# Perceiver kernel: the sixth and last sublayers rewritten, ternary weights made beside earlier work, three smaller reorderings

## The chip, the core and the metric

The kernel runs on one core of a Trainium2 chip. The time is that of one execution on the device in microseconds (us), the median of several runs. The core's engines have a queue each and run side by side: TensorE (PE in the views; PEld is its load of the stationary operand), VectorE (DVE), ScalarE (ACT), GpSimd (POOL) and SyncE (SP), which here issues the DMAs. An engine works its queue off in order, so a waiting instruction holds up all behind it.

## The reference

Twelve sublayers, each `x = x + f(layernorm(x))`, on x of 16 x 64 tokens and 256 features. The sixth (number 5 in the code) and the last (number 11) are feed-forward blocks with ternary weights and 1024 hidden features:

```python
def _L1_ffn_ref(x, W1, b1, W2, b2):          # number 5
    def bitlinear(x, W, b):
        w_scale = jnp.clip(jnp.mean(jnp.abs(W)), EPS, None)
        Wq = _ste(W, jnp.clip(jnp.round(W / w_scale), -1.0, 1.0) * w_scale)
        x_scale = jnp.clip(jnp.max(jnp.abs(x), axis=-1, keepdims=True), EPS, None)
        xq = _ste(x, jnp.clip(jnp.round(x * (QB / x_scale)), -QB - 1.0, QB) * (x_scale / QB))
        return jnp.einsum('bnd,hd->bnh', xq, Wq) + b
    h = bitlinear(x, W1, b1)
    h = jax.nn.gelu(h, approximate=False)
    return bitlinear(h, W2, b2)

def _L3_ffn_ref(x, w_up, w_down):            # number 11
    def _ternary_linear(x, w):
        alpha = jnp.mean(jnp.abs(w))
        w_t = jnp.sign(w) * (jnp.abs(w) > 0.5 * alpha).astype(w.dtype)
...
        rms = jnp.sqrt(jnp.sum(x * x, axis=-1, keepdims=True)) / jnp.sqrt(jnp.asarray(d, x.dtype))
        x_norm = x / (rms + EPS)
        return jnp.einsum('bsd,fd->bsf', x_norm, w_q)
    h = jax.nn.gelu(_ternary_linear(x, w_up), approximate=False)
    return _ternary_linear(h, w_down)
```

Numbers 4 and 10 contain a selective scan over the 64 tokens of a sequence with 16 states (4 has 256 channels, 10 has 512); number 7 is a gated delta rule with a gate that mixes three branches.

## The kernel before

The 1024 tokens are 8 tiles of 128 partitions. The stream x (`k.x`, x_tok in the views) stays in SBUF; `k.xn` (xn_tok) holds the normalised tokens and is free as scratch between uses, `k.xnT` (xn_feat) their transpose. Each sublayer is a row of blocks; the engines meet at the end of a block, and `clear` resets the semaphores. Weights lie in two buffers (weights in the views), and those of the next sublayer are loaded during the current one.

`normalize` (L131) computes mean and variance, scales each tile and transposes it through PSUM. `token_product` (L2606) multiplies feature-major data by a weight, tile by tile in two PSUM banks, and VectorE takes each tile out.

Sublayer 5 (L2228) first makes integer weights in a block of its own (L2249): sums of absolute values, a matmul with ones that adds them up over the partitions, then three passes over each 128x2048 weight. Then `two_layers` (L2141) pipelines the 8 tiles with three in flight: VectorE quantises a tile of x (L2277 to L2288), TensorE transposes it and forms the hidden tile, VectorE scales it and adds a bias (L2292), ScalarE applies Gelu (L2302), VectorE finds the row maximum and quantises in three passes (L2281 to L2283), TensorE transposes eight blocks and multiplies by the second weight, and VectorE adds the result to x (L2305, L2307). The matmuls are bf16. `link` makes VectorE wait for its own previous instruction.

Sublayer 11 (L2313) has the same form in fp32. Its weights are made by comparison with a threshold (L2348, L2349). Each row of x and of the hidden tile is divided by its root mean square before it is transposed, so ScalarE's squares and roots (L2360 to L2375) stand inside the pipeline. At the end of the program one DMA stores all of x (L3639).

The scan (`selective_scan`, L2776) runs half the tokens at a time. For each of 16 states n and each chunk c of 128 channels (two in sublayer 4, four in 10) ScalarE makes a decay (L2836), GpSimd a drive (L2847), VectorE scans (L2857) and multiplies by a row of C (L2867), and TensorE adds that up with the identity (L2816). The rows B and C of state n are spread over the partitions by TensorE (`spread`, L2809), three states ahead, behind the last accumulation of a state; ScalarE copies the B row to SBUF for GpSimd (`copy_b`, L2828).

In sublayer 7 `alternate` (L3149) deals out the pieces between the `yield`s of three generators, one turn after another, on every engine: `solve` for tile j (its chain of products L3268, L3277, L3280), `apply` for tile j-1 and `mix` for tile j-2 (gate, root, transposition L3355, product L3360, addition to x L3521). The queue order of each engine is the order of these pieces.

## Time and profile before

| | us |
|---|---|
| median of 3 runs | 3095.65 (3093.58 to 3100.72) |
| profiled execution, own time | 3086.22 |
| its span, first to last instruction | 3084.4 |
| PE busy, share of the span | 2160.1 (70%) |
| DVE busy | 2126.4 (69%) |
| ACT busy | 1118.5 (36%) |
| POOL busy | 857.4 (28%) |

The mean granted TensorE clock is 0.835 of full speed. The busy shares are means over twelve different sublayers; no engine is the bound of all, so each stage is read by its own timeline. A timeline row gives the start, the duration, the engine, the line, output<-inputs with shapes, how many instructions are merged, and in brackets how long the engine stood idle before it and what released it.

### The profile page before, as it was taken

The page shows a single profiled execution, that of the slowest core. Times are in us where ns is not written, and L with a number is a line of the kernel's source. Part 1 is how long each engine was busy: PE and PEld are TensorE (multiplying, and loading weights), DVE is VectorE, ACT ScalarE, POOL GpSimd, SP SyncE. Part 2 cuts the span into 40 slices and gives each one's busy share as a digit, 9 for nine tenths or more (in the row PEclk, how much of TensorE's full clock was granted, in tenths as well). Part 3 has the DMA queues.
Part 4 walks back from the last instruction along what each step waited for, and adds up shares of the span by engine and source line. Part 5 has one row for each costly group of instructions (what it writes and reads, how often), then busy time and mean ns, then how long its engine had stood idle before and what let it go on. Part 6 is the DMA issues. An engine that isn't in the chain of part 4 may idle for free. (4 is left out here: it accounts for less than half of the span.)

```text
span 3084.4 us, 42263 instructions
## 1 busy us (share of the span) xinstructions
PE 2160.1 (70%) x15028; PEld 1456.0 (47%) x15028; DVE 2126.4 (69%) x5404; ACT 1118.5 (36%) x2319; POOL 857.4 (28%) x616
## 2 busy tenths in 40 slices
PE   5577767776675789856657468888885776566656
PEld 3455555554453667622125247447774552111144
DVE  4999999999744556558864857754443255999931
ACT  2344333344333244343321246423332344333234
POOL 2223222222130300024410022064320141798800
PEclk9788888888777789976778679989996898798878
DMA  4111111111100054300000023000002000000000
GB/s 167 56 57 65 61 57 58 55 66 55 48 20 30 3 199 168 124 37 0 0 1 9 0 99 105 24 1 1 1 1 70 28 1 28 1 0 0 0 1 14
DMA packets 41657, 131.97 MB, mean 43 GB/s; under 512 B 4336, under 2 KB 10608, under 8 KB 35568
## 3 DMA queue, kind: packets, MB, share of 16 engines
q1 hardware_dynamic: 41456, 129.36, 11.3%
q8 instruction: 118, 1.93, 0.2%
q14 instruction: 83, 0.68, 0.1%
HBM read 82.16 MB, written 47.19 MB: 42 GB/s over the span
## 5 line engine op out<-in xcount | busy, mean ns | idle before, releaser
L2847 POOL TENSOR_TENSOR sub_drive<-sub_delta_u,xn_tok 128x512 f32<-128x512 f32 x192 | 360.3, 1905 | 129.9 <-ACT xn_tok L2828 99.7
L2816 PE MATMUL banks<-sub_state_out,ident 128*128 128x512 f32 x384 | 276.3, 815 | 153.9 <-DVE sub_state_out L2867 152.7
L2857 DVE TENSOR_TENSOR_SCAN sub_state<-sub_decay,sub_drive 128x512 f32<-128x512 f32 x192 | 328.5, 1713 | 44.5 <-ACT sub_decay L2836 35.0
L984 DVE MATCH_REPLACE8 sub_topk_work<-sub_topk_best,sub_topk_work 128x256 f32<-128x256 f32 x896 | 356.6, 410 | 0.0
L977 DVE MAX8 sub_topk_best<-sub_topk_work 128x8 f32<-128x256 f32 x896 | 312.9, 412 | 0.0
L1030 POOL TENSOR_TENSOR sub_probs<-sub_probs,sub_topk_work 128x1024 f32<-128x1024 f32 x32 | 75.5, 2360 | 583.1 <-ACT sub_topk_work L605 583.1
L2816 PEld LDWEIGHTS banks<-sub_state_out,ident 128*128 128x128 f32 x384 | 76.5, 240 | 323.2 <-DVE sub_state_out L2867 321.4
L482 PE MATMUL banks<-fold,sub_own_out 128*128 128x64 f32 x64 | 21.8, 443 | 210.4 <-DVE sub_own_out L655 210.4
L863 PE MATMUL banks<-ctx_feat,weights 128*128 128x256 f32 x512 | 149.4, 445 | 10.8 <-ACT weights L904 10.8
L2836 ACT ACTIVATE sub_decay<-sub_delta,sub_neg_a 128x504 f32 x192 | 128.8, 711 | 59.1 <-DVE sub_state L2857 59.1
L870 PE MATMUL banks<-weights,ctx_feat 128*128 128x512 f32 x256 | 131.9, 642 | 11.3 <-ACT weights L904 11.3
L863 PEld LDWEIGHTS banks<-ctx_feat,weights 128*128 128x128 f32 x512 | 113.6, 228 | 30.1 <-ACT weights L904 11.6
L2867 DVE TENSOR_TENSOR sub_state_out<-sub_state,banks 128x512 f32<-128x512 f32 x192 | 125.6, 656 | 0.0
L904 ACT COPY weights<-banks 128x512 f32<-128x512 f32 x128 | 74.3, 581 | 139.4 <-PE banks L863 80.1
L216 PE MATMUL banks<-ident,xn_tok 128*128 128x128 f32 x224 | 51.0, 421 | 105.1 <-DVE xn_tok L170 105.1
L482 PEld LDWEIGHTS banks<-fold,sub_own_out 128*128 128x128 f32 x64 | 15.8, 307 | 228.7 <-DVE sub_own_out L655 228.7
L2828 ACT COPY xn_tok<-banks 128x512 f32<-128x512 f32 x64 | 37.2, 585 | 211.9 <-PE banks L2809 211.8
L216 PEld LDWEIGHTS banks<-ident,xn_tok 128*128 128x128 f32 x224 | 45.0, 222 | 112.6 <-DVE xn_tok L170 112.1
L2809 PE MATMUL banks<-sub_bc_split,sub_row_pick 96*128 x128 | 54.6, 524 | 60.9 <-PEq L84 58.7
L245 PE MATMUL banks<-xn_feat,weights 128*128 128x512 f32 x160 | 77.8, 648 | 26.1 <-PEq L84 26.1
L1853 DVE RECIPROCAL sub_row_inverse<-banks 128x256 f32<-128x256 f32 x32 | 56.2, 1758 | 56.4 <-PE banks L1798 56.4
L572 ACT ACTIVATE sub_oT<-banks,weights 128x64 f32<-128x64 f32 x32 | 10.0, 313 | 221.9 <-PE banks L482 221.9
(561 smaller groups left out, 5299.1 us busy)
## 6 DMA issues: line engine op xcount, KB each, us to landing
kv<-weights SPq DMA_DIRECT2D x144, 256.0 KB, 2.0
sub_kv_pairs<-kv SPq DMA_DIRECT2D x32, 1024.0 KB, 6.3
kv<-weights SPq DMA_DIRECT2D x16, 512.0 KB, 2.6
sub_kv_pairs<-kv SPq DMA_DIRECT2D x16, 512.0 KB, 3.5
ctx_feat<-in_ctxT SPq DMA_DIRECT2D x1, 4096.0 KB, 15.4
sub_kv_pairs<-kv SPq DMA_DIRECT2D x16, 256.0 KB, 3.8
sub_ctx_rows<-in_ctx SPq DMA_DIRECT2D x1, 4096.0 KB, 15.6
weights<-in_w SPq DMA_DIRECT2D x1, 3771.0 KB, 20.4
```

The lines of the kernel that those rows point to most:

```text
L216: last = nc.tensor.transpose(k.banks[:, CHUNKS * h + c, t * P:(t + 1) * P], k.xn[:, 4 * h + t, c * P:(c + 1) * P], k.ident[:, :])
L245: last = nc.tensor.matmul(k.banks[0:m, n % 4, :], w[:, c, col:col + m], src[:, c, h * BANK:(h + 1) * BANK], start=(c == 0), stop=(c == chu ...
L863: last = nc.tensor.matmul(out, self.wk3[:, c, f:f + P], k.ctxT[:, c, keys], **flags)
L870: last = nc.tensor.matmul(bank, k.ctxT[:, c, part], self.wv3[:, c, n % 2 * BANK:(n % 2 + 1) * BANK], **flags)
L977: step(nc.vector.max(best[:, i, :], src[:, i, :]))
L984: step(nc.vector.match_replace(work[:, g % 2, i, :], best[:, i, :], src[:, i, :], NEG))
L1030: nc.gpsimd.tensor_tensor(a.probs[:, g % 2], a.probs[:, g % 2], work[:, g % 2], ALU.subtract).then_inc(k.sem("picked_ready"), 1)
L2816: nc.tensor.matmul(k.banks[:, c, :], k.ident[:, :], part[:, i % NP, :], start=(n == 0), stop=(n == STATES - 1)).then_inc(k.sem("parts_used ...
L2836: nc.scalar.activation(decay[:, i % NB, :].rearrange("p (b s) -> p b s", s=SEQ)[:, :, 1:], delta[:, c, cols].rearrange("p (b s) -> p b s", ...
L2847: nc.gpsimd.tensor_tensor(drive[:, i % ND, :], du[:, c, cols], brow[:, n % (AHEAD + 1), :], ALU.mult).then_inc(k.sem("drive_ready"), 1)
L2857: nc.vector.tensor_tensor_scan(state[:, i % NS, :], decay[:, i % NB, :], drive[:, i % ND, :], 0.0, ALU.mult, ALU.add).then_inc(k.sem("scan ...
L2867: nc.vector.tensor_tensor(part[:, m % NP, :], state[:, m % NS, :], c_bank(n), ALU.mult).then_inc(k.sem("parts_ready"), 1)
```

## The change

- **Sublayer 5.** `TernaryIntegers` makes the integer weights during the second `token_product` of sublayer 4: ScalarE sums absolute values, TensorE adds them up behind tile 3, VectorE makes each weight in three passes between the tiles. The block keeps all of x's quantised tiles: the scales of four tiles are found at once, ScalarE multiplies by them, and one VectorE pass adds and subtracts the rounding constant. The hidden tile is quantised in the same way, with two buffers, and without the two clipping passes. b2 is added to x once, for all tiles. `normalize` no longer transposes here.
- **Sublayer 11.** `TernaryWeights` does the like beside sublayer 10's `token_product`. The root mean square of x is folded into `normalize` (`twice`, `unit`). The first product has features on partitions, so no transposes are left in the block; the second root mean square is applied to the output. VectorE squares and adds hidden features; TensorE sums these over partitions in eight matmuls of one column. Each tile is stored when it is done.
- **`token_product`** uses four PSUM banks.
- **Scan (sublayers 4 and 10).** `copy_b(n + 1)` moves from ahead of the decays of state n to behind them.
- **Sublayer 7.** The transposition of a mixed tile and what follows it come two turns later, and the root one turn later.

```diff
                     dve.wait_ge(k.sem("std_again"), n + 1)
+                    if unit:
+                        link(nc.vector.tensor_scalar(rate[:, tiles], rate[:, tiles], 1e-8, None, ALU.add))
...
+        if t in (4, 5):
+            i = t - 4
+            link(nc.vector.tensor_scalar(work, self.flat[i], ws[:, 2 + i:3 + i], ROUND, ALU.mult, ALU.add))
+            link(nc.vector.tensor_scalar(work, work, ROUND, 1.0, ALU.subtract, ALU.min))
+            link(nc.vector.tensor_scalar(self.ints[i], work, -1.0, None, ALU.max))
...
+        def scales(dve, link, s, at, src, factor, ready):
+
+            link(nc.vector.tensor_reduce(s[:, 0, at], src, AX_X, ALU.max, apply_absolute_value=True))
+            link(nc.vector.tensor_scalar(s[:, 0, at], s[:, 0, at], 1e-5, None, ALU.max))
+            link(nc.vector.reciprocal(s[:, 1, at], s[:, 0, at]))
+            nc.vector.tensor_scalar(s[:, 1, at], s[:, 1, at], QB, None, ALU.mult).then_inc(k.sem(ready), 1)
+            nc.vector.tensor_scalar(s[:, 2, at], s[:, 0, at], factor, None, ALU.mult).then_inc(k.sem("factor_ready"), 1)
...
+                def x_scaled(h):
+                    act.wait_ge(k.sem("x_inverse"), h + 1)
+                    for t in range(4 * h, 4 * h + 4):
+                        last = nc.scalar.activation(k.xn[:, t, :], k.xn[:, t, :], ACT.Copy, scale=xs[:, 1, t:t + 1])
+                    last.then_inc(k.sem("x_scaled"), 1)
...
+                        act.wait_ge(k.sem("hidden_read"), s + 1)
+                        nc.scalar.activation(hid[:, s % 2, :], hid[:, s % 2, :], ACT.Gelu).then_inc(k.sem("gelu_ready"), 1)
...
+                        act.wait_ge(k.sem("h_inverse"), s + 1)
+                        nc.scalar.activation(hid[:, s % 2, :], hid[:, s % 2, :], ACT.Copy, scale=hs[:, 1, s:s + 1]).then_inc(k.sem("h_scaled"), 1)
...
+                nc.vector.tensor_tensor(k.x[:, :, :], k.x[:, :, :], w["b2"].unsqueeze(1).broadcast_to([P, TILES, D]), ALU.add).then_inc(k.sem("x_biased"), 1)
...
+                        nc.vector.scalar_tensor_tensor(hid[:, s % 2, :], k.banks[:, 2 * (s % 2):2 * (s % 2) + 2, :].rearrange("p h n -> p (h n)"),
+                                                       xs[:, 2, s:s + 1], w["b1"], ALU.mult, ALU.add).then_inc(k.sem("hidden_read"), 1)
...
+                        dve.wait_ge(k.sem("h_scaled"), s)
...
+                        nc.vector.tensor_scalar(hq[:, (s - 1) % 2, :], hid[:, (s - 1) % 2, :], ROUND, ROUND, ALU.add, ALU.subtract).then_inc(k.sem("hq_ready"), 1)
...
+                        nc.vector.scalar_tensor_tensor(k.x[:, t, :], k.banks[:, 5 + t % 2, 0:D], hs[:, 2, t:t + 1], k.x[:, t, :],
+                                                       ALU.mult, ALU.add).then_inc(k.sem("added"), 1)
...
+                        scales(dve, link, hs, slice(s, s + 1), hid[:, s % 2, :], ws[:, 5:6], "h_inverse")
...
+                    for i in range(CHUNKS):
+                        last = nc.tensor.matmul(k.banks[:, n % 4, :], w["w1"][:, i, c * P:(c + 1) * P], k.xnT[:, i, h * BANK:(h + 1) * BANK],
+                                                start=(i == 0), stop=(i == CHUNKS - 1))
...
+                        last = nc.tensor.matmul(k.banks[:, 4 + t % 4, 0:D], hidT[:, c, t * P:(t + 1) * P], w["w2"][:, c, :],
+                                                start=(c == 0), stop=(c == nh - 1))
...
+                            last = nc.tensor.matmul(norms[:, j:j + 1], total[:, j * P:(j + 1) * P], w["ones"][:, 0:1], start=True, stop=True)
...
+                    nc.scalar.activation(hidT[:, c, h * BANK:(h + 1) * BANK], k.banks[:, n % 4, :], ACT.Gelu).then_inc(k.sem("gelu_ready"), 1)
...
+                    link(nc.vector.tensor_tensor(square[:, n % 2, :], hidT[:, c, cols], hidT[:, c, cols], ALU.mult))
...
+                    nc.vector.tensor_tensor(total[:, cols], total[:, cols], square[:, n % 2, :], ALU.add).then_inc(k.sem("total_ready"), 1)
...
+                    nc.vector.scalar_tensor_tensor(k.x[:, t, :], k.banks[:, 4 + t % 4, 0:D], rate[:, t:t + 1], k.x[:, t, :],
+                                                   ALU.mult, ALU.add).then_inc(k.sem("added"), 1)
...
+                for t in range(TILES):
+                    sp.wait_ge(k.sem("added"), t + 1)
+                    k.store_tile(sp, t)
...
-        def quantize(dve, link, src, out, n, s, ready):
-
-            scale, inverse = s[:, 0:1], s[:, 1:2]
-            link(nc.vector.tensor_reduce(scale, src, AX_X, ALU.max, apply_absolute_value=True))
-            link(nc.vector.tensor_scalar(scale, scale, 1e-5, None, ALU.max))
-            link(nc.vector.reciprocal(inverse, scale))
-            link(nc.vector.tensor_scalar(inverse, inverse, QB, None, ALU.mult))
-            link(nc.vector.tensor_scalar(work[:, 0:n], src, inverse, ROUND, ALU.mult, ALU.add))
-            link(nc.vector.tensor_scalar(work[:, 0:n], work[:, 0:n], ROUND, QB, ALU.subtract, ALU.min))
-            nc.vector.tensor_scalar(out, work[:, 0:n], -QB - 1.0, None, ALU.max).then_inc(k.sem(ready), 1)
...
-        def h_act(act, link, j):
...
-            nc.scalar.activation(hid[:, :], k.banks[:, 2:4, :].rearrange("p h n -> p (h n)"), ACT.Gelu).then_inc(k.sem("hidden_read"), 1)
...
-            link(nc.scalar.activation(work[:, HIDDEN:], hid[:, :], ACT.Square, accum_out=s))
-            nc.scalar.activation(s, s, ACT.Sqrt, scale=1.0 / HIDDEN).then_inc(k.sem("h_rms"), 1)
...
             for t in range(TILES):
-                if t >= 2:
-                    pe.wait_ge(k.sem("tile_used"), t - 1)
+                if t >= 4:
+                    pe.wait_ge(k.sem("tile_used"), t - 3)
...
+                if beside and t == 3:
+                    beside.pe(pe)
...
+        if t % 2:
+            link(nc.vector.tensor_scalar(self.work, self.flat[i], th[:, 2 + i:3 + i], None, ALU.is_lt))
+        else:
+            link(nc.vector.scalar_tensor_tensor(self.flat[i], self.flat[i], th[:, i:i + 1], self.work, ALU.is_gt, ALU.subtract))
...
                 for i, (n, c) in enumerate(units):
-                    if c == 0 and n + 1 < STATES:
-                        copy_b(n + 1)
                     if i >= NB:
...
                                          scale=neg_a[:, c, n:n + 1]).then_inc(k.sem("decay_ready"), 1)
+                    if c == chunks - 1 and n + 1 < STATES:
+                        copy_b(n + 1)
...
                     yield
+                    yield
+                    yield
                     wait("out_ready", 1)
                     for c in range(CHUNKS):
...
+                    yield
                     wait("mean_square", 1)
                     nc.scalar.activation(gm[:, :], gm[:, :], ACT.Sqrt).then_inc(k.sem("root"), 1)
+                    yield
                     yield
...
                     yield
+                    yield
+                    yield
                     wait("branch_ready", 1)
                     dst = k.x[:, j, :]
...
+            if layer in (4, 10):
+                k.next_weights, k.next_loaded = views(layer + 1), (loaded, 16 * (i + 2))
...
+            elif layer == 5:
+                how |= dict(turn=False)
+            elif layer == 11:
+                how |= dict(twice=True, unit=True)
...
-                sp.dma_start(dram["out"].rearrange("(t c) s d -> (c s) t d", c=PER_TILE), k.x[:, :, :]).then_inc(stored, 16)
-                sp.wait_ge(stored, 16)
+                sp.wait_ge(stored, 16 * TILES)
```

**ScalarE, first states of sublayer 4's scan.** xn_tok is the copied B row, sub_decay the decay. Before:

```order
L2828 COPY xn_tok<-banks 128x512 [waits rows_spread] x2
L2836 ISA
L2836 ACTIVATE sub_decay<-sub_delta,sub_neg_a 128x8x63
L2836 ISA
L2836 ACTIVATE sub_decay<-sub_delta,sub_neg_a 128x8x63
L2828 COPY xn_tok<-banks 128x512 [waits rows_spread]
L2836 ACTIVATE sub_decay<-sub_delta,sub_neg_a 128x8x63 x2
```

Now:

```order
L2891 COPY xn_tok<-banks 128x512 [waits rows_spread]
L2897 ISA
L2897 ACTIVATE sub_decay<-sub_delta,sub_neg_a 128x8x63
L2897 ISA
L2897 ACTIVATE sub_decay<-sub_delta,sub_neg_a 128x8x63
L2891 COPY xn_tok<-banks 128x512 [waits rows_spread]
L2897 ACTIVATE sub_decay<-sub_delta,sub_neg_a 128x8x63 x2
```

The second copy stands behind the first two decays, and each later copy behind the two decays of the state before instead of ahead of them.

**TensorE, end of a round of sublayer 7.** L3268, L3277 and L3280 (now L3331, L3340, L3343) are the chain of `solve`; sub_mix_out is the mixed tile. Before:

```order
L3268 MATMUL banks<-weights 128x128 x4
L3277 MATMUL banks<-weights,sub_inverseT 128x128 x4
L3280 MATMUL banks<-sub_inverseT,weights 128x128 x4
L3355 MATMUL banks<-ident,sub_mix_out 128x128 x2
L3268 MATMUL banks<-weights 128x128 x4
L3360 MATMUL banks<-weights,sub_mix_outT 128x256 x2
L3280 MATMUL banks<-sub_inverseT,weights 128x128 x4
L3249 MATMUL banks<-ident,sub_delta_q 128x128 x2
```

Now:

```order
L3331 MATMUL banks<-weights 128x128 x4
L3340 MATMUL banks<-weights,sub_inverseT 128x128 x4
L3343 MATMUL banks<-sub_inverseT,weights 128x128 x4
L3331 MATMUL banks<-weights 128x128 x4
L3343 MATMUL banks<-sub_inverseT,weights 128x128 x4
L3420 MATMUL banks<-ident,sub_mix_out 128x128 x2
L3425 MATMUL banks<-weights,sub_mix_outT 128x256 x2
L3312 MATMUL banks<-ident,sub_delta_q 128x128 x2
```

The transposition of the mixed tile stood ahead of the last product of the chain, and the product with sub_mix_outT ahead of its last step; both now stand behind them.

**VectorE, one tile of sublayer 5**, from one bias to the next. Before:

```order
L2277 TENSOR_REDUCE sub_row_scales<-sub_hidden 128x1
L2278 TENSOR_SCALAR sub_row_scales<-sub_row_scales 128x1
L2279 RECIPROCAL sub_row_scales<-sub_row_scales 128x1
L2280 TENSOR_SCALAR sub_row_scales<-sub_row_scales 128x1
L2281 TENSOR_SCALAR sub_quant_work<-sub_hidden,sub_row_scales 128x1024
L2282 TENSOR_SCALAR sub_quant_work<-sub_quant_work 128x1024
L2283 TENSOR_SCALAR sub_hq<-sub_quant_work 128x1024
L2298 TENSOR_TENSOR sub_row_scales<-sub_row_scales,sub_w_scales 128x1
L2305 SCALAR_TENSOR_TENSOR sub_quant_work<-banks,sub_row_scales,weights 128x256
L2307 TENSOR_TENSOR x_tok<-x_tok,sub_quant_work 128x256
L2292 SCALAR_TENSOR_TENSOR sub_hidden<-banks,sub_row_scales,weights 128x1024
```

(ahead of these stand the eight of a tile of x, of the same form). Now:

```order
L2305 SCALAR_TENSOR_TENSOR sub_hidden<-banks,sub_x_scales,weights 128x1024
L2313 TENSOR_SCALAR sub_hq<-sub_hidden 128x1024
L2320 SCALAR_TENSOR_TENSOR x_tok<-banks,sub_h_scales,x_tok 128x256
L2202 TENSOR_REDUCE sub_h_scales<-sub_hidden 128x1
L2203 TENSOR_SCALAR sub_h_scales<-sub_h_scales 128x1
L2204 RECIPROCAL sub_h_scales<-sub_h_scales 128x1
L2205 TENSOR_SCALAR sub_h_scales<-sub_h_scales 128x1
L2206 TENSOR_SCALAR sub_h_scales<-sub_h_scales,weights 128x1
```

Of a tile there remain one rounding pass over the hidden features, one addition to x and the scales; the passes over x are gone from the tile.

## Rows read from the trace of the kernel before

**Rows 1.** Windows: scans (4, 4, 10), two products of 4, blocks 5, 11.

```profile
core 0: us, PE busy (x) PEld busy (x) DVE busy (x) ACT busy (x) POOL busy (x), PEclk, DMA share, GB/s
1378.40:1468.80 90.40, 61.66 (x88) 18.48 (x88) 76.10 (x64) 26.46 (x45) 43.33 (x31) 0.64 0.00 0
1476.40:1563.00 86.60, 55.25 (x87) 16.62 (x88) 76.03 (x64) 26.47 (x45) 43.25 (x31) 0.76 0.00 0
2639.30:2777.10 137.80, 89.95 (x154) 26.17 (x152) 137.74 (x128) 49.20 (x78) 133.83 (x63) 0.87 0.00 0
1605.70:1633.50 27.80, 27.70 (x64) 12.07 (x64) 10.39 (x15) 8.98 (x16) 0.00 (x0) 1.00 0.00 1
1635.40:1663.50 28.10, 27.97 (x128) 24.12 (x128) 3.00 (x8) 0.00 (x0) 0.00 (x0) 1.00 0.00 1
1712.00:1786.90 74.90, 36.13 (x176) 19.15 (x176) 63.30 (x152) 21.98 (x26) 0.00 (x0) 0.64 0.00 0
2970.20:3077.80 107.60, 78.98 (x272) 51.23 (x272) 16.92 (x56) 54.79 (x88) 0.00 (x0) 0.88 0.00 0
```

**Rows 2.** Timeline, scan of sublayer 4: start, duration, what, [idle before].

```profile
1397.07 2.08 PE L2816 MATMUL banks<-sub_state_out,ident 128*128 128x512 f32 x2 [0.76 <-DVE sub_state_out L2867]
...
1399.61 0.58 ACT L2828 COPY xn_tok<-banks 128x512 f32<-128x512 f32 x1 [4.40 <-PE banks L2809]
...
1400.27 1.28 POOL L2847 TENSOR_TENSOR sub_drive<-sub_delta_u,xn_tok 128x512 f32<-128x512 f32 x1 [2.46 <-ACT xn_tok L2828]
1400.84 1.80 DVE L2857 TENSOR_TENSOR_SCAN sub_state<-sub_decay,sub_drive 128x512 f32<-128x512 f32 x1 [1.37 <-ACT sub_decay L2836]
```

**Rows 3.** Timeline, scan of sublayer 10.

```profile
2638.84 31.31 POOL L2847 TENSOR_TENSOR sub_drive<-sub_delta_u,xn_tok 128x512 f32<-128x512 f32 x15
...
2648.12 1.64 DVE L2857 TENSOR_TENSOR_SCAN sub_state<-sub_decay,sub_drive 128x512 f32<-128x512 f32 x1
```

**Rows 4.** Groups, block of sublayer 5: count | busy us, mean ns | idle before.

```profile
L2292 DVE SCALAR_TENSOR_TENSOR sub_hidden<-banks,sub_row_scales,weights 128x1024 f32<-128x1024 f32 x8 | 10.3, 1284 | 3.1 <-PE banks L2178 2.9
L2277 DVE TENSOR_REDUCE sub_row_scales<-sub_hidden 128x1 f32<-128x1024 f32 x8 | 9.8, 1220 | 1.4 <-ACT sub_hidden L2302 1.2
...
L2302 ACT ACTIVATE sub_hidden<-sub_hidden 128x1024 f32<-128x1024 f32 x8 | 8.5, 1057 | 5.2 <-DVE sub_hidden L2292 5.2
...
L2283 DVE TENSOR_SCALAR sub_hq<-sub_quant_work 128x1024 bf16<-128x1024 f32 x8 | 5.6, 694 | 0.3
...
L2279 DVE RECIPROCAL sub_row_scales<-sub_row_scales 128x1 f32<-128x1 f32 x16 | 2.6, 164 | 0.6
```

**Rows 5.** Timeline of VectorE at the start of sublayer 5.

```profile
1697.29 4.48 DVE L2222 TENSOR_REDUCE sub_quant_work<-weights 128x32 f32<-128x2048 f32 x2 [0.82 <-PEq L84]
...
1717.01 1.28 DVE L2292 SCALAR_TENSOR_TENSOR sub_hidden<-banks,sub_row_scales,weights 128x1024 f32<-128x1024 f32 x1 [2.86 <-PE banks L2178]
```

**Rows 6.** Timeline, end of one round of sublayer 7.

```profile
2205.84 0.69 DVE L3457 TENSOR_TENSOR weights<-weights,banks 128x512 f32<-128x512 f32 x1
...
2208.18 0.44 PE L3355 MATMUL banks<-ident,sub_mix_out 128*128 128x128 f32 x2 [2.71 <-DVE sub_mix_out L3516]
...
2210.11 1.91 PE L3360 MATMUL banks<-weights,sub_mix_outT 128*128 128x256 f32 x4
...
2211.81 1.12 PE L3280 MATMUL banks<-sub_inverseT,weights 128*128 128x128 f32 x8
...
2213.87 0.41 PE L3249 MATMUL banks<-ident,sub_delta_q 128*128 128x128 f32 x2 [0.94 <-issue]
```

**Rows 7.** Groups of VectorE while sublayer 11 makes its weights.

```profile
L2349 DVE SCALAR_TENSOR_TENSOR sub_w_tern<-weights,sub_thresholds,sub_work 128x2048 f32<-128x2048 f32 x2 | 4.7, 2351 | 0.1
...
L2348 DVE TENSOR_SCALAR sub_work<-weights,sub_thresholds 128x2048 f32<-128x2048 f32 x2 | 2.6, 1286 | 0.1
```

**Rows 8.** Timeline, last tile of sublayer 10 and the end of the kernel.

```profile
2947.56 0.43 DVE L2886 BATCH_NORM_STATS2 ln_stats<-x_tok 128x6 f32<-128x256 f32 x1
...
3077.29 0.42 DVE L2382 TENSOR_TENSOR x_tok<-x_tok,banks 128x256 f32<-128x256 f32 x1 [8.41 <-PE banks L2170]
```

**Rows 9.** DMA issues, last 16 us: count, KB each, us from issue to landing.

```profile
out_x<-x_tok SPq DMA_DIRECT2D x1, 1024.0 KB, 4.4
```

412 lines of the change are left out of this document (225 added, 187 removed).

## The prediction, made before the changed kernel ran

> **What bounds the kernel now.** The change touches four stages, so I read each by windows first (busy time against length), then the timeline at its edges. In the scan of sublayer 4, 32 scans take 90.4 and 86.6 us, with VectorE busy 76 and TensorE 62 and 55 [rows 1]: no engine is full, so waits set the pace. The 64 scans of the first half of sublayer 10, the same instructions on the same shapes, take 137.8 us with VectorE busy 137.7 [rows 1]: there VectorE is the bound. The reader should see the pace: 2.82 and 2.71 us a scan against 137.8 / 64 = 2.153. The timeline names the wait: the row copy idles 4.40 us for TensorE, the drive behind it 2.46, the scan 1.37 for its decay [rows 2], while GpSimd in sublayer 10 runs 15 drives without a gap [rows 3]. In the block of sublayer 5 VectorE is busy 63.3 of 74.9 us, TensorE 36 at a clock of 0.64 [rows 1]: VectorE with waits for its neighbours [rows 4]. In sublayer 11 TensorE is busy 79.0 of 107.6 [rows 1], with gaps in which it waits for the other engines.
>
> The sum is made against the profiled execution, 3086.2 us; it lies 9.4 below the median of 3095.65, and I add that at the end.
>
> **Scan of sublayer 4.** Now ScalarE's queue has the copy of the next B row ahead of a state's two decays. The copy waits for the spread, which waits behind the last accumulation of the state before; the decays, which need neither, wait with it, and with them the scan, so nothing runs ahead. Behind the change the decays are free, and only the drive hangs on the copy. Does the copy then come in time? From the last scan part of state n-2 the chain is accumulation 2.1 at most (two matmuls take 2.08 [rows 2]), spread 0.5 to 0.85 (estimate: half of 2.08 at the clock of 0.64 is 1.04, at full clock 0.43 by the 27.7 / 64 of [rows 1]), copy 0.58, drive 1.28 [rows 2], up to 2.09 as under load (31.31 / 15 [rows 3]): 4.5 to 5.6 us. The three scans that cover it take 3 x 2.153 = 6.5. It fits, with 0.9 to spare in the worst case. TensorE needs 62 and 55 us a half even at clocks of 0.64 and 0.76 [rows 1], less than 32 x 2.153 = 68.9, so it isn't next. VectorE's own work is: 64 x 2.153 = 137.8 against 177.0. That is -39.2, less 0.8 for the first state, whose second copy now comes behind its decays: **-38.4**. VectorE shows 76.1 busy in a half now, 2.38 a scan [rows 1], more than 2.153; if that stretch is work and not a scan waiting inside itself, the gain is 177.0 - 152.1 = 24.9. I take 2.153, because sublayer 10 keeps it over 64 scans with no gap. In sublayer 10 a state has four units, VectorE has no wait to lose; -0.6 at the starts, if anything.
>
> How do two engines share the memory here? Sublayer 10 shows GpSimd's drive stretched to 2.09 us where it is 1.28 alone, with VectorE full [rows 1 to 3]. The Trainium skill, page "SBUF — State Buffer", section "Who interferes with whom", says that a VectorE instruction with two SBUF inputs contends with a GpSimd instruction that reads SBUF, and that the one that comes second blocks fully. If drive and scan never overlapped, a unit would cost 1.28 + about 1.21 (estimate: a scan reads 2 x 512 elements, and a pass over 1024 takes 1.22 [rows 4]) = 2.49 us, 79.7 a half, and the gain would be 17.4 in place of 38.4. The 2.153 of sublayer 10 contains this contention already, so it decides.
>
> **Sublayer 5.** Its weights start at 1697.29 with 4.48 us of sums [rows 5], and the first bias comes at 1717.01. The sums go to ScalarE and the three passes a weight (0.9 to 1.3 us each, estimate from the 1.29 pass over the same shape [rows 7]) to the second token product of sublayer 4, where VectorE is busy 3.0 of 28.1 us and ScalarE 0 [rows 1]: 7.6 us in 25 of idle time, spread over two tiles of 3.5 us each. Cover: TensorE's 64 matmuls. If they ran over, they would cost at most 1 or 2. The normalisation drops its transposes, -2. So the block starts near 1695.3. Ahead of the first bias stand now two reductions with scales (2 x 2.0), the scaling by ScalarE (1.06 to 1.5), a rounding 0.69 [rows 4], four transposes 0.9, the copy back 1.0, a first matmul group: 8.7 in all, first bias 1704.0 instead of 1717.0.
>
> Per tile now: (1786.9 - 1712) over 8 and a bit, 8.5 us with both quantisations. Then: bias 1.28, reduction 1.22, rounding 0.69 [rows 4], output 0.48 (an addition of the size takes 0.42 [rows 8]), four small steps of 0.16 [rows 4] less overlap 0.55, so 4.2 of work; rounding and output stand between bias and the reduction and cover the Gelu (1.06 [rows 4]), all but 0.1 or 0.2. I take 4.5; TensorE at the half clock, as now, needs about as much (36.1 / 8 = 4.5 [rows 1]), and that sets the lower bound. From 1704.0: 8 x 4.5 = 36.0, and a tail of scaling, rounding, transposes, copy, eight matmuls and output, 6.2: end 1746.2. Against 1786.9 that is **-40.7**, with 35 to 44 as the range (pitch 4.35 to 5.1).
>
> **Sublayer 7.** TensorE's transposition L3355 waits 2.71 us for the mixed tile, while the update that the next chain product needs ended at 2205.84 + 0.69 = 2206.5; that product stands behind it, so it starts 1.8 late, and the product L3360 (1.91) stands ahead of the chain's last step [rows 6]. With both moved behind, the chain product can start at 2206.65 and the next round not at 2213.87 but near 2211.4, once the moved matmuls have run after the last step: -2.5. The six rounds with both a chain and a mixed tile gain it: **-15**. The bounds: 1.3 a round (8), if the moved product only fills the gap ahead of the next round, and 2.8 (17).
>
> **Sublayer 11.** Its weight block on VectorE, 14.1 us from the last normalised tile, goes (sums 4.5 to ScalarE, beside the scan's end). The four passes, 2 x (1.29 + 2.35) = 7.3 us [rows 7], stand behind the last four tiles of the product of sublayer 10, where VectorE idles about 0.84 of every 1.72 us. So that product becomes bound by VectorE: +4.35 on 2947.6 + 0.4 [rows 8]. The normalisation gets six small steps of about 0.2 and a second root: +1.3. So the block starts near 2961.75.
>
> The block itself: 16 units of two matmuls of 512 columns, 27.7 us at full clock as in the feature-major product of sublayer 4, plus 1.7 while the clock is still low; 64 matmuls of 256 columns at 27.97 / 64 = 0.437, 28.0 [rows 1]; eight matmuls of one column, 2.0 (estimate, 0 to 4: the shortest matmul of the rows, 0.22, to twice that each, with waits). Sum 59.4: the last ends at 3021.2, the addition at 3021.9. TensorE's pitch of 1.73 a unit covers the Gelu (a copy of its size takes 0.58 [rows 2]) and VectorE's square and sum (2 x 0.69 [rows 6]). No transpose, no row-wise root is left in the block. Behind the last addition now: 1.9 us to the issue and 4.4 for 1024 KB [rows 8, 9]. Of the eight small stores seven are covered; for the last I take the middle between nothing and these 6.3, 3.1. End 3025.0 against 3084.4: **-59.4**, range 54 to 63.
>
> More banks in the token product: 0, as TensorE is busy 27.97 of 28.1 there [rows 1].
>
> Sum: -38.4 - 0.6 - 40.7 - 15 - 59.4 = -154.1. From 3086.2 that is 2932.1; with the 9.4 back, **2941 us**.
>
> **Rivals.** (1) The scan of sublayer 4 gains in part, 17 to 25 us instead of 39, by engines that block each other, as worked out above: 2955 to 2962. For it: VectorE's 2.38 a scan; against it: sublayer 10. (2) Two of the other terms fall short: TensorE at half clock in blocks 5 and 11 (clock 0.64 now [rows 1]; with a low clock sublayer 11's first product alone would cost up to 27 more), or the rounds of sublayer 7 give 1.3: 15 to 27 short, 2955 to 2968. (3) The change doesn't do what it says: in sublayer 4 the wait for the row moves from the decay to the drive and the pace stays at 2.77: 2941 + 39 = 2980. For it: the drive waits 2.46 for the copy today. Against it: the 4.5 to 5.6 us worked out above. (4) The other side, slower: the row copy, spread and accumulation run one after another for every state (1.9 + 0.85 + 0.58 + 1.28 = 4.6 us each on top of the scans), because the copy now sits behind the decays, which wait for free buffers. In both scans, 64 states, 295 us more: about 3236. It decides from 154 / 64 = 2.4 us a state upwards. Against it: sublayer 10 has four units between two copies, 8.6 us of cover.
>
> **Chances.** Forecast 0.70; (1) 0.13; (2) 0.12; (3) 0.03; (4) 0.01; 0.01 for no change, all gains lost in several places. The forecast's own bounds: the best values of all terms (63 + 44 + 17 and the scan) give 2931 less the smaller ends, say 2926; the range goes up to the end of rival (2), 2968, and leaves out (3) and (4). A measurement of this kernel can tell some 0.2% (6 us) from no change; only (4) is slower, so faster 0.98, same 0.01, slower 0.01.
>
> **What would show it.** Scan of 4: both halves 69 to 71 us, VectorE busy over 95%, the wait for decays gone; GpSimd's drive near 2 us. Wrong, if a drive waits for the copy once in a state, or VectorE shows 2.4 a scan. Block 5: pitch of the bias 4.5, first bias near 9 us behind the last normalised tile; wrong, if the bias waits for TensorE. Rounds of 7: 31.3 us instead of 33.8. Block 11: TensorE without gaps over 2 us, clock 1.00 from the third unit on; VectorE's four passes end about 4 us behind the last matmul of sublayer 10. The whole is wrong, if sublayer 10 moves by more than 2 us either way.

## The result, and the profile after the change

The changed kernel takes 2935.89 us (median of 4 runs, 2931.45 to 2941.63) against 3098.18 for the kernel before beside it (3093.58 to 3104.67): ratio 0.9476, 95% interval 0.9449 to 0.9503. Forecast: 2941, range 2926 to 2968. The profiled execution took 2932.60 us, its span 2930.7; that of before had 3084.4. The spans differ by 153.7 us; the sum had 154.1, which is closer than its terms were. By landmarks in the two timelines (us from the start of the span):

| stage, from landmark to landmark | before | after | difference | forecast |
|---|---|---|---|---|
| up to the first scan of sublayer 4 | 1378.42 | 1377.46 | -1.0 | 0 |
| scans of 4, up to the first L2871 / L2934 behind the second half | 186.60 | 148.91 | -37.7 | -38.4 |
| the products of 4, up to the last tile of the second | 98.43 | 98.38 | -0.1 | 0 |
| from there to the last addition of 5 | 123.00 | 81.37 | -41.6 | -40.7 |
| 6 and 7, up to the last addition of 7 | 574.09 | 562.65 | -11.4 | -15 |
| 8, 9 and the opening of 10 | 278.82 | 279.61 | +0.8 | 0 |
| scans of 10 | 287.23 | 287.84 | +0.6 | -0.6 |
| from there to the end | 157.81 | 94.48 | -63.3 | -59.4 |

Windows over the stretches of [rows 1] (columns as there): the two halves of sublayer 4's scan, the first of sublayer 10's, the second product of 4, blocks 5 and 11.

```profile
core 0: us, PE busy (x) PEld busy (x) DVE busy (x) ACT busy (x) POOL busy (x), PEclk, DMA share, GB/s
1377.46:1447.30 69.84, 46.39 (x87) 13.99 (x88) 69.84 (x64) 26.67 (x45) 64.31 (x31) 0.85 0.00 0
1454.90:1524.80 69.90, 46.64 (x88) 13.72 (x88) 69.80 (x64) 26.75 (x45) 64.59 (x31) 0.85 0.00 0
2548.40:2686.40 138.00, 93.56 (x153) 27.23 (x154) 138.00 (x128) 50.85 (x77) 134.09 (x63) 0.83 0.00 0
1597.00:1625.20 28.20, 27.72 (x129) 23.86 (x128) 11.08 (x17) 3.51 (x4) 0.00 (x0) 1.00 0.00 1
1655.80:1706.60 50.80, 26.09 (x176) 14.99 (x176) 39.42 (x78) 32.54 (x36) 0.00 (x0) 0.80 0.00 1
2870.90:2928.60 57.70, 57.12 (x208) 38.18 (x208) 25.01 (x40) 12.28 (x19) 0.00 (x0) 1.00 0.05 16
```

In the halves of the scan VectorE is never idle, 69.84 us busy of 69.84; it was 76.10 of 90.40. (What its busy time holds beside its own work is asked in experiment 7.) TensorE's granted clock rose from 0.64 and 0.76 to 0.85, and block 11 runs at full clock with TensorE busy 57.12 of 57.70. In the second product of 4 VectorE's busy time went from 3.00 to 11.08 and TensorE's stayed (27.97 to 27.72): the weights are made there at no cost.

The timeline of a state of sublayer 4's scan, after:

```profile
1399.59 1.64 DVE L2920 TENSOR_TENSOR_SCAN sub_state<-sub_decay,sub_drive 128x512 f32<-128x512 f32 x1
...
1399.89 0.59 ACT L2891 COPY xn_tok<-banks 128x512 f32<-128x512 f32 x1 [3.47 <-PE banks L2872]
...
1400.37 1.32 ACT L2897 ACTIVATE sub_decay<-sub_delta,sub_neg_a 128x504 f32 x2
1400.55 16.86 POOL L2910 TENSOR_TENSOR sub_drive<-sub_delta_u,xn_tok 128x512 f32<-128x512 f32 x8 [0.40 <-ACT xn_tok L2891]
1401.15 0.66 DVE L2930 TENSOR_TENSOR sub_state_out<-sub_state,banks 128x512 f32<-128x512 f32 x1
```

In [rows 2] the copy waited 4.40 us, the drive behind it 2.46 and the scan 1.37. The copy still waits for its row (3.47), but the decays of this state are long done, VectorE shows no idle time before scan or multiplication, and GpSimd has one gap of 0.40.

Block 5, from the timeline of VectorE: the start, the first bias, one tile, the end.

```profile
1656.61 1.22 DVE L2202 TENSOR_REDUCE sub_x_scales<-xn_tok 128x4 f32<-128x1024 f32 x1 [0.79 <-PEq L84]
...
1665.17 1.28 DVE L2305 SCALAR_TENSOR_TENSOR sub_hidden<-banks,sub_x_scales,weights 128x1024 f32<-128x1024 f32 x1 [1.93 <-PE banks L2230]
...
1683.19 1.28 DVE L2305 SCALAR_TENSOR_TENSOR sub_hidden<-banks,sub_x_scales,weights 128x1024 f32<-128x1024 f32 x1
1684.38 0.69 DVE L2313 TENSOR_SCALAR sub_hq<-sub_hidden 128x1024 bf16<-128x1024 f32 x1
1684.98 0.48 DVE L2320 SCALAR_TENSOR_TENSOR x_tok<-banks,sub_h_scales,x_tok 128x256 f32<-128x256 f32 x1
1685.59 1.22 DVE L2202 TENSOR_REDUCE sub_h_scales<-sub_hidden 128x1 f32<-128x1024 f32 x1
...
1687.43 1.28 DVE L2305 SCALAR_TENSOR_TENSOR sub_hidden<-banks,sub_x_scales,weights 128x1024 f32<-128x1024 f32 x1
...
1706.12 0.48 DVE L2320 SCALAR_TENSOR_TENSOR x_tok<-banks,sub_h_scales,x_tok 128x256 f32<-128x256 f32 x1 [3.73 <-PE banks L2252]
```

The bias's pitch is 4.24 (1683.19 to 1687.43). The first bias waits 1.93 us for TensorE and the third 0.99; from the third to the eighth VectorE has no gap over 0.13 us: it is the bound.

TensorE and VectorE at the end of one full round of sublayer 7, after:

```profile
2121.33 1.13 PE L3331 MATMUL banks<-weights 128*128 128x128 f32 x8 [1.16 <-issue]
...
2122.41 0.43 DVE L3583 TENSOR_TENSOR sub_mix_out<-sub_mix_out,weights 128x256 f32<-128x256 f32 x1
...
2123.13 1.16 PE L3343 MATMUL banks<-sub_inverseT,weights 128*128 128x128 f32 x8 [0.68 <-ACT weights L3448]
...
2124.13 0.38 PE L3420 MATMUL banks<-ident,sub_mix_out 128*128 128x128 f32 x2
...
2124.97 1.14 PE L3425 MATMUL banks<-weights,sub_mix_outT 128*128 128x256 f32 x4 [0.46 <-ACT sub_mix_outT L3493]
...
2125.94 0.38 PE L3312 MATMUL banks<-ident,sub_delta_q 128*128 128x128 f32 x2
```

The chain's product (2121.33) no longer stands behind the mixed tile (2122.41), and the next round (2125.94) follows it at once. And VectorE beside sublayer 10's product, with the end of the kernel:

```profile
2849.77 0.42 DVE L2947 TENSOR_TENSOR x_tok<-x_tok,banks 128x256 f32<-128x256 f32 x1 [0.84 <-PE banks L2633]
...
2850.82 1.28 DVE L2688 TENSOR_SCALAR xn_tok<-weights,sub_thresholds 128x2048 f32<-128x2048 f32 x1
2852.14 0.42 DVE L2947 TENSOR_TENSOR x_tok<-x_tok,banks 128x256 f32<-128x256 f32 x1
...
2852.94 2.34 DVE L2690 SCALAR_TENSOR_TENSOR weights<-weights,sub_thresholds,xn_tok 128x2048 f32<-128x2048 f32 x1
...
2856.11 1.27 DVE L2688 TENSOR_SCALAR xn_tok<-weights,sub_thresholds 128x2048 f32<-128x2048 f32 x1
...
2858.21 2.33 DVE L2690 SCALAR_TENSOR_TENSOR weights<-weights,sub_thresholds,xn_tok 128x2048 f32<-128x2048 f32 x1
2860.58 0.42 DVE L2947 TENSOR_TENSOR x_tok<-x_tok,banks 128x256 f32<-128x256 f32 x1
...
2928.08 0.48 DVE L2393 SCALAR_TENSOR_TENSOR x_tok<-banks,sub_hidden_rate,x_tok 128x256 f32<-128x256 f32 x1 [2.97 <-PE banks L2357]
```

VectorE idles 0.84 before tile 3 and not at all from there to the last tile, so the four passes do set the end of this product, as forecast. TensorE in block 11, its first product and the eight sums of one column:

```profile
2870.92 27.70 PE L2349 MATMUL banks<-xn_feat,weights 128*128 128x512 f32 x64 [1.66 <-PEq L84]
...
2901.92 1.84 PE L2363 MATMUL banks<-weights,sub_square_total 128*128 128x1 f32 x16
```

### The profile page after: what moved, and what is told of

Same layout as the page of the kernel before. It is cut to its first block and busy times, and to the rows that moved or that the text cites. A ratio compares the mean times of both kernels' runs of the same rounds, so it can differ in the third digit from the quotient of the medians.

```text
span 2930.7 us, 41836 instructions
## 1 busy us (share of the span) xinstructions
PE 2090.6 (71%) x14948; PEld 1418.4 (48%) x14948; DVE 2089.2 (71%) x5311; ACT 1097.8 (37%) x2265; POOL 900.1 (31%) x616
## 3 DMA queue, kind: packets, MB, share of 16 engines
q8 instruction: 118, 1.93, 0.3%
## 5 line engine op out<-in xcount | busy, mean ns | idle before, releaser
L2910 POOL TENSOR_TENSOR sub_drive<-sub_delta_u,xn_tok 128x512 f32<-128x512 f32 x192 | 402.6, 2136 | 53.2 <-ACT xn_tok L2891 53.2
L2879 PE MATMUL banks<-sub_state_out,ident 128*128 128x512 f32 x384 | 254.1, 752 | 138.6 <-DVE sub_state_out L2930 137.6
L2920 DVE TENSOR_TENSOR_SCAN sub_state<-sub_decay,sub_drive 128x512 f32<-128x512 f32 x192 | 318.8, 1662 | 19.0 <-POOL sub_drive L2910 19.0
L2879 PEld LDWEIGHTS banks<-sub_state_out,ident 128*128 128x128 f32 x384 | 69.6, 219 | 296.3 <-DVE sub_state_out L2930 293.8
L3288 POOL TENSOR_TENSOR weights<-weights 128x512 f32<-128x512 f32 x40 | 43.0, 1092 | 138.4 <-ACT weights L3439 110.8
```

The source lines that it names most:

```text
L2879: nc.tensor.matmul(k.banks[:, c, :], k.ident[:, :], part[:, i % NP, :], start=(n == 0), stop=(n == STATES - 1)).then_inc(k.sem("parts_used ...
L2910: nc.gpsimd.tensor_tensor(drive[:, i % ND, :], du[:, c, cols], brow[:, n % (AHEAD + 1), :], ALU.mult).then_inc(k.sem("drive_ready"), 1)
L2920: nc.vector.tensor_tensor_scan(state[:, i % NS, :], decay[:, i % NB, :], drive[:, i % ND, :], 0.0, ALU.mult, ALU.add).then_inc(k.sem("scan ...
```

## The experiments

Each kernel ran beside the kernel before; times of its own are medians. Whole times of one kernel scatter by some 5 us either way, and the changed kernel itself was measured twice, 2935.89 and 2943.32 us. Profiles differ by over 10 us in stretches that an edit doesn't touch (the one up to the first scan took 1376 to 1389 us), so parts are read inside their stage.

**1. The copy of the B row.** One kernel has this edit alone, the other is the changed kernel without it.

```diff
-                    if c == 0 and n + 1 < STATES:
-                        copy_b(n + 1)
...
+                    if c == chunks - 1 and n + 1 < STATES:
+                        copy_b(n + 1)
```

> The kernel before with one edit: in both scans the copy of the next B row stands behind the decays of a state. Theory (VectorE is next, at the pace of sublayer 10, 2.153 us a scan): the two halves of sublayer 4's scan take 69 to 70 us each instead of 90.4 and 86.6, the scans of sublayer 10 stay within 1 us, and the kernel is 38 to 39 us shorter. Rival (VectorE and GpSimd block each other for whole instructions): 80 us a half, 17 us shorter. Rival (the wait moves to the drive): no change.

> The changed kernel with one part undone: the copy of the B row stands again ahead of the decays. If the parts add up, the halves of sublayer 4's scan go back to 87 to 90 us and the kernel is 37 to 39 us longer than the changed one, about 2972. If something else of the change carried part of the gain, the halves stay under 80.

Alone: 3055.20 us against 3091.51, ratio 0.9868 (0.9849 to 0.9887), 36 us. Undone: 2983.50, ratio 0.9633 (0.9614 to 0.9652), 40 to 48 us more than the two measurements of the kernel with it. The windows of the halves, alone:

```profile
core 0: us, PE busy (x) PEld busy (x) DVE busy (x) ACT busy (x) POOL busy (x), PEclk, DMA share, GB/s
1383.50:1453.40 69.90, 45.32 (x88) 13.67 (x89) 69.78 (x64) 26.63 (x45) 64.66 (x31) 0.88 0.00 0
1460.90:1530.80 69.90, 45.31 (x87) 13.50 (x88) 69.88 (x64) 26.72 (x45) 64.89 (x31) 0.87 0.00 0
```

and undone:

```profile
core 0: us, PE busy (x) PEld busy (x) DVE busy (x) ACT busy (x) POOL busy (x), PEclk, DMA share, GB/s
1388.50:1477.60 89.10, 60.42 (x87) 18.00 (x88) 75.83 (x64) 26.43 (x45) 43.11 (x31) 0.65 0.00 0
1485.50:1574.70 89.20, 58.05 (x87) 17.54 (x88) 75.74 (x64) 26.44 (x45) 42.99 (x31) 0.69 0.00 0
```

One queue position carries the whole gain of this stage, in either kernel: 69.9 us a half with it, 87 to 90 without. VectorE's 76 us of busy time is no floor, it falls to 69.8 with the waits.

**2. The turns of sublayer 7.** Alone, and then the changed kernel without them beside the changed kernel itself.

```diff
                     yield
+                    yield
+                    yield
                     wait("out_ready", 1)
```

> The kernel before with one edit: in sublayer 7 the transposition of the mixed tile and what follows come two turns later, the root one turn later. Theory: five rounds take 31.2 us instead of 33.8, the sixth full round gains nothing, because its mixed tile now holds up the first product of the next round, and the two last rounds lose about 1.5: 11 to 12 us shorter. Rival (six rounds gain 2.5 each, as forecast): 15 us shorter.

> The changed kernel once more, unaltered, beside the next two on the same chip, so that parts of some us can be compared. Expected 2930 to 2940 us.

> The changed kernel with the turns of sublayer 7 undone. The stage, read alone, gained 11 us in the kernel before with the turns added, but that kernel's time fell by 2 (interval -7 to +2). Theory (the stage's gain is real and the rest is scatter of the clock in other stages): 8 to 12 us longer than the changed kernel. Rival (later stages give it back, as the clock is lower in them): 2 to 4 us longer, and the loss is seen between the last mixed tile and sublayer 10's scan.

Alone: 3089.51 against 3091.51, ratio 0.9991 (0.9976 to 1.0007). Its sublayer 7, from TensorE's first transposition to that of the last mixed tile, takes 285.5 us against 296.6, 11.1 less, as expected, but the whole shows 2 where 11 to 12 were expected. The other pair: the changed kernel again 2943.32 (2935.54 to 2948.01; 2930 to 2940 were expected), with the turns undone 2954.53 (2948.54 to 2960.61), 11.2 us more, and the stage 296.6 against 285.2, 11.4. So in this pair the stage's gain reaches the end of the kernel. In the profile of the first run the stretch from the second half of sublayer 4's scan to block 5's first bias, which the turns don't touch, is 9 us longer than before's. Why the median of that kernel is higher too was not pursued.

The stage by rounds (from one round's first transposition on TensorE to the next's): third round 33.48 to 31.20, the next four 33.83 to 31.17, together -12.9; from the last full round's start to the transposition of the last mixed tile 75.74 to 77.23, +1.5. Timeline of the changed kernel at the end of the last full round:

```profile
2219.29 1.67 PE L3425 MATMUL banks<-weights,sub_mix_outT 128*128 128x256 f32 x4 [0.46 <-ACT sub_mix_outT L3493]
2221.00 0.42 DVE L3590 TENSOR_TENSOR x_tok<-x_tok,banks 128x256 f32<-128x256 f32 x1 [1.87 <-PE banks L3425]
...
2221.47 0.20 PEld L3390 LDWEIGHTS banks<-ident,sub_delta_v 128*128 128x128 f32 x2 [0.92 <-DVE x_tok L3590]
```

The next round begins with a transposition (2221.47) into the bank that the addition 2221.00 reads, and waits for it. In the rounds with a chain other products stand ahead of that transposition; in this one nothing does, so the later mixed tile is on the path.

**3. Four banks in the token product.**

```diff
-                if t >= 4:
-                    pe.wait_ge(k.sem("tile_used"), t - 3)
+                if t >= 2:
+                    pe.wait_ge(k.sem("tile_used"), t - 1)
...
-                    last = nc.tensor.matmul(k.banks[:, t % 4, 0:D], src[:, c, t * P:(t + 1) * P], w[:, c, :],
+                    last = nc.tensor.matmul(k.banks[:, t % 2, 0:D], src[:, c, t * P:(t + 1) * P], w[:, c, :],
```

> The changed kernel with two PSUM banks in the token product instead of four. The forecast put the banks at nothing. Theory now: beside the product in sublayer 4 VectorE's three passes hold a tile for 4.2 us against a pitch of 3.47, and in sublayer 10 for 2.2 to 3.2 against 1.73, so with two banks TensorE waits: 1 us longer in sublayer 4, 0 to 1 in sublayer 10, where VectorE sets the end anyway, and some tenths in the other products; 1 to 3 us in all. Rival (forecast): 0.

2940.74 us, ratio 0.9507 (0.9489 to 0.9524), 3 us less than the changed kernel's own second measurement. In sublayer 4's second product the additions span 24.5 us in both kernels, in sublayer 10's 16.68 and 16.61. The expectation missed and the forecast's 0 stands: two long tiles in a row put VectorE 1.7 us behind at the seventh addition, TensorE's 64 matmuls still run without a gap (14.11 us in both kernels), and the eighth is only 0.2 late. In this stage two banks are enough.

**4. Weights in blocks of their own.** The same instructions, behind the token products.

```diff
-        token_product(k, hidden, w["w2"], HIDDEN // P, add_s, TernaryIntegers(k, k.next_weights, k.next_loaded))
+        token_product(k, hidden, w["w2"], HIDDEN // P, add_s)
+        own_block(k, TernaryIntegers(k, k.next_weights, k.next_loaded))
```

(and so with TernaryWeights).

> The changed kernel with the ternary weights of sublayers 5 and 11 made by the same instructions in blocks of their own behind the token products, not beside them. Theory (beside the product they are hidden but for 4 us in sublayer 10): each block costs ScalarE's sums 4.3, a matmul and scales 2, and the passes, 7.6 in sublayer 5 and 7.3 in 11, with about 1 us for a further block: 15 us in sublayer 5 and 15 - 4 = 11 in sublayer 11, 25 to 27 us longer. Rival (most of the gain of these sublayers is the weights' move): 35 or more.

2966.37 us, ratio 0.9588 (0.9562 to 0.9614), 23 to 30 us more than the two measurements of the changed kernel. In the profile the distance from sublayer 4's last tile of the product to the next statistics goes from 1.26 to 15.03 us (+13.8), that from the second scan of 10 to the last addition from 231.6 to 239.8 (+8.2), 22.0 together against the 25 to 27 expected (15 and 11). Of the 41.6 and 63.3 us that these two stages gained the move is 14 and 8. The rest, 28 and 55 us by subtraction, belongs to the fewer passes and the other layout; no run takes these apart, but for the pass of the next experiment.

**5. One more pass in block 5.**

```diff
+                        link(nc.vector.tensor_scalar(hid[:, (s - 1) % 2, :], hid[:, (s - 1) % 2, :], QB, None, ALU.min))
                         nc.vector.tensor_scalar(hq[:, (s - 1) % 2, :], hid[:, (s - 1) % 2, :], ROUND, ROUND, ALU.add, ALU.subtract).then_inc(k.sem("hq_ready"), 1)
```

> The changed kernel with one pass more over the hidden features in sublayer 5 (a minimum at the upper bound, 0.69 us a tile, plus its link). Theory (VectorE bounds the block): the bias's pitch goes from 4.24 to 4.8 to 5.0 us and the block is 5 to 6 us longer. Rival (TensorE at the half clock bounds it): under 2 us.

2944.00 us, ratio 0.9519 (0.9489 to 0.9550). The block, first bias to last addition: 46.02 us against 40.95, +5.1 for eight passes of 0.69 (5.5); most pitches go from 4.24 to 4.75 (4.8 to 5.0 expected). VectorE pays for nearly every pass, and the rival (under 2 us) is out.

**6. One store at the end.**

```diff
-                for t in range(TILES):
-                    sp.wait_ge(k.sem("added"), t + 1)
-                    k.store_tile(sp, t)
...
+                sp.dma_start(dram["out"].rearrange("(t c) s d -> (c s) t d", c=PER_TILE), k.x[:, :, :]).then_inc(stored, 16)
```

> The changed kernel with one store of 1024 KB at the end, as before the change, instead of eight behind the tiles. Theory: the last addition stays where it is, and behind it come 6.7 us instead of 2.1: 4 to 5 us longer. Rival (the eight stores cost the last tiles time): under 3.

2940.31 us, ratio 0.9505 (0.9479 to 0.9532), which alone can't be told from the changed kernel. In its profile the span ends 5.8 us behind the last addition (2930.90 to 2936.7), in the changed kernel 2.1 (2928.56 to 2930.7): +3.7, between the 4 to 5 expected and the rival's "under 3".

**7. What GpSimd costs VectorE.** The pace of 2.15 us a scan decided between forecast and first rival. What makes it? A kernel whose GpSimd makes only the first three drives of a half in sublayer 4 (so its output is not the reference's) shows the scan without its neighbour:

```diff
                 for i, (n, c) in enumerate(units):
+                    if chunks == 2 and i >= ND:
+                        break
                     if c == 0:
                         pool.wait_ge(k.sem("b_copied"), n + 1)
```

> The changed kernel, but in sublayer 4's scan GpSimd makes only the first three drives of a half and VectorE scans those again and again, so 29 of 32 drives are left out. It measures what GpSimd costs VectorE. If the two share a path to the memory, the scan falls from 1.66 to 1.21 us once GpSimd is silent and the half from 69.9 to 56 to 58 us. If VectorE's own work is the bound, it stays at 1.66 and 69 us.

A single run, 2913.16 us. VectorE's timeline in the scan:

```profile
1399.71 1.21 DVE L2922 TENSOR_TENSOR_SCAN sub_state<-sub_decay,sub_drive 128x512 f32<-128x512 f32 x1
1400.84 0.66 DVE L2932 TENSOR_TENSOR sub_state_out<-sub_state,banks 128x512 f32<-128x512 f32 x1
1401.42 1.21 DVE L2922 TENSOR_TENSOR_SCAN sub_state<-sub_decay,sub_drive 128x512 f32<-128x512 f32 x1
```

The scan takes 1.21 and the pace is 1.71. From the first scan to the last of a half it is 54.5 us instead of 67.5. So 0.44 of each 2.15 us is GpSimd's doing; in sublayer 10, where the scan shows 1.65 too, it should be the same. The trace of the kernel before already held this comparison. At the end of sublayer 10's scan the last drive ends at 2920.21, and of VectorE's last two scans only the first overlaps it:

```profile
2919.66 1.64 DVE L2857 TENSOR_TENSOR_SCAN sub_state<-sub_decay,sub_drive 128x512 f32<-128x512 f32 x1
...
2921.80 1.21 DVE L2857 TENSOR_TENSOR_SCAN sub_state<-sub_decay,sub_drive 128x512 f32<-128x512 f32 x1
```

Next, the cause. A scan reads decay and drive, both in SBUF. Here ScalarE writes the decays to PSUM instead: both of sublayer 4's, every second one of sublayer 10's, as banks allow.

```diff
+    def decay_at(i):
+        if chunks == 2:
+            return k.banks[:, 6 + i % 2, :], 2
+        if i % 2 == 0:
+            return k.banks[:, 7, :], 2
+        return decay[:, (i // 2) % NB, :], 2 * NB
...
-                        nc.vector.tensor_tensor_scan(state[:, i % NS, :], decay[:, i % NB, :], drive[:, i % ND, :], 0.0, ALU.mult,
+                        nc.vector.tensor_tensor_scan(state[:, i % NS, :], decay_at(i)[0], drive[:, i % ND, :], 0.0, ALU.mult,
```

> The changed kernel with the decays of both scans written to PSUM, two banks in sublayer 4, one bank for every second decay in sublayer 10; the rows of C keep two banks and come two states ahead. VectorE's scan then has one input in SBUF beside GpSimd's drive, not two. In the run without drives the scan fell from 1.65 to 1.21 us. Theory (the cost is the second SBUF input, as the Trainium skill, page SBUF - State Buffer, section Who interferes with whom, has it): scan 1.21 and drive 1.28 in sublayer 4, a half 56 to 58 us instead of 69.9; in sublayer 10 half of the scans so, 120 to 125 us a half instead of 138; together 50 us shorter. Rival (GpSimd slows any scan): halves unchanged. Other rival (a scan pays for reading PSUM what it saves, or the rows of C come late): 65 to 70 us a half in sublayer 4.

2857.41 us (2853.89 to 2861.47), ratio 0.9240 (0.9220 to 0.9260), 86 us less than the changed kernel beside it. A half of sublayer 4's scan, first to last scan: 52.6 us instead of 67.6; of sublayer 10's: 108.4 instead of 135.7. Twice 15.0 and twice 27.3 are 84.6. The timeline in sublayer 4:

```profile
1399.64 0.69 ACT L2913 ACTIVATE banks<-sub_delta,sub_neg_a 128x504 f32 x1 [0.51 <-DVE sub_state L2936]
1400.11 1.22 DVE L2936 TENSOR_TENSOR_SCAN sub_state<-banks,sub_drive 128x512 f32<-128x512 f32 x1
...
1401.24 0.66 DVE L2946 TENSOR_TENSOR sub_state_out<-sub_state,banks 128x512 f32<-128x512 f32 x1
...
1402.63 2.51 POOL L2926 TENSOR_TENSOR sub_drive<-sub_delta_u,xn_tok 128x512 f32<-128x512 f32 x2 [0.92 <-ACT xn_tok L2906]
...
1403.53 1.22 DVE L2936 TENSOR_TENSOR_SCAN sub_state<-banks,sub_drive 128x512 f32<-128x512 f32 x1
```

and the groups inside the first half of sublayer 10 (count | busy us, mean ns | idle before):

```profile
L2926 POOL TENSOR_TENSOR sub_drive<-sub_delta_u,xn_tok 128x512 f32<-128x512 f32 x59 | 100.6, 1744 | 0.0
...
L2936 DVE TENSOR_TENSOR_SCAN sub_state<-banks,sub_drive 128x512 f32<-128x512 f32 x30 | 36.4, 1214 | 0.0
L2936 DVE TENSOR_TENSOR_SCAN sub_state<-sub_decay,sub_drive 128x512 f32<-128x512 f32 x29 | 35.3, 1216 | 0.0
```

Two drives take 2.51 us together, 1.28 each as alone, beside scans of 1.22: nothing is left of the interference, though GpSimd makes the same 32 drives. (ScalarE wrote its decays to SBUF in the run without drives too, and the scan took 1.21 there, so it isn't ScalarE's writing that slows the scan.) The Trainium skill, page "SBUF — State Buffer", section "Who interferes with whom", has it that a VectorE instruction with two SBUF inputs contends with a GpSimd instruction that reads SBUF, and one with a single SBUF input, outside VectorE's two-port modes, does not; this pair of kernels agrees (1.22 us for 1.65). The sum expected, 50 us, was too low, above all for sublayer 10: there even the scans with both inputs in SBUF take 1.216 us. Its drives take 1.27 and 2.24 us in turn (mean 1.744), the long one beside a scan with both inputs in SBUF: it is now the drive that waits, and two drives with that wait (3.43 us) still keep up with two units of VectorE (3.43). The scans of 10 gain all of the 0.43 us, not half of it.

**8. A version with two smaller repairs more**: the thresholds of sublayer 11 two tiles sooner, and the turns of sublayer 7 for the first five mixed tiles alone.

```diff
-                if beside and t == 3:
+                if beside and t == beside.AT:
...
-                    yield
-                    yield
+                    if j < 5:
+                        yield
+                        yield
                     wait("out_ready", 1)
```

> The last kernel (decays in PSUM) with two edits more: the thresholds of sublayer 11 are summed behind the second tile of sublayer 10's product and the four passes stand behind tiles 1 to 4, and the turns of sublayer 7 are added for the first five mixed tiles alone. Theory: VectorE works from the second tile on without idling, so the product's last tile is done 2 to 3 us sooner, and sublayer 7 keeps its five gains and saves the 0.5 us that the sixth gave back: 2.5 to 3.5 us shorter than 2857.4, about 2854, in the stages; the whole kernel's scatter is as large. Rival (TensorE waits for VectorE, which holds the banks): the product no shorter.

2858.86 us (2855.84 to 2859.72), ratio 0.9232 (0.9217 to 0.9248): as the kernel without them. In the profiles sublayer 10's product, first to last addition, takes 14.73 us instead of 16.69 (-2.0), sublayer 7 284.85 instead of 285.17 (-0.3). Both went the expected way in their stage, and 2.3 us is below what the whole can show.

## Why the prediction was right, and where it was not

**Scan of 4**: -37.7 for -38.4. The step that mattered was to read the pace from sublayer 10 (2.153) and not from VectorE's busy time (2.38 a scan) nor from durations alone (2.49). It measured 67.5 / 31 = 2.18 in both halves. The chain to the copy fitted into the three scans, as worked out: GpSimd has three short gaps (0.40 to 0.61 us) in 32 drives. One figure in it was read too low: the 2.09 us of a drive under load is a mean over 15 of which the first still ran alone (1.27); the others take 2.18, which leaves 0.8 to spare in the worst case. The first rival (17 to 25) was wrong about size only: the two engines do hold each other up, by 0.44 us a scan, and sublayer 10's pace held that already. The full blocking that the prediction cites from the Trainium skill would make 2.49 us of each pair; 2.15 was measured, and the measurement decides. (With 2.49 the gain would have been 177.0 - 159.4 = 17.6 us; the prediction's 17.4 is a slip.) TensorE was not next here, its clock rose to 0.85.

**Block 5**: -41.6 for -40.7. Weights beside the product: no cost (27.97 to 27.72 us of TensorE). First bias 8.6 us behind the block's start (8.7). Pitch 4.24 where no one waits, 4.39 as a mean (4.5). The one step that read wrong was the lower bound: TensorE was taken to need 4.5 us a tile, about as much as VectorE, and was busy 26.09 us for eight, 3.3 each, at a clock of 0.80. The extra pass shows VectorE as the bound. The stated range doesn't fit its own pitches either: 4.35 gives 41.9, not 44.

**Sublayer 7**: -11.4 for -15. The step that failed is "the six rounds with both a chain and a mixed tile gain it". The move was sized rightly (2.66 a round, forecast 2.5), but only five rounds gain; behind the sixth no chain follows, the next round's transposition waits for the addition of the mixed tile that was moved back, and from there to the end of the stage 1.5 us are lost. In the forecast the moved work had a cover that ends with the chains, and I didn't ask what covers it in the last one.

**Sublayer 11**: -63.3 for -59.4, four terms mis-sized, all the same way. The passes beside the product cost 3.8 (4.35; the prediction's own rows, 7.3 less four idle times of 0.84, give 3.9). TensorE had no slow start: the first product took 27.7 us, not 29.4, the clock being 1.00 over the whole block. The eight sums and their waits cost 1.4 (57.1 less 55.7), not 2.0. Behind the last addition come 2.1 us, not 3.1; the range for the store was 0 to 6.3.

**Sublayer 10's scans and what lies between**: +0.6 for -0.6, and +0.8 for 0.

So the span's 153.7 against 154.1 owes something to luck: sublayer 7's 3.6 us too much and sublayer 11's 3.9 too little cancel. The median moved by 162, not 154, as the profiled execution of before lay 9 to 12 us below its median and that of after 3; the forecast added 9.4 back where 3 was right, and that is why 2941 lies 5 us above 2935.89.

Of the second rival neither half came: the clock was 0.80 in block 5, where VectorE is the bound, and 1.00 in block 11, and the rounds of sublayer 7 gave 2.66 us, not 1.3. The rival on the other side, a row copy that serialises every state, did not occur at any place. That the change does nothing in sublayer 4 was refuted by both kernels of experiment 1.

## What to carry to other kernels

An instruction that waits in an engine's queue holds all behind it; where the same code runs at a better pace elsewhere in the kernel, that pace can forecast what is left once the wait goes; here it did so to about 1% (2.153 for 2.18). Ask of each moved step what covers it in the last round of a pipeline too. When VectorE and GpSimd are both full at durations longer than they have alone, look at where their operands lie before taking the pace for a floor: moving one operand of the scan to PSUM was worth 86 us, more than any part of this change.
